# Normalisations written into the programs of the stages ahead of them, and barriers with fewer engines

### What does this kernel compute?

```python
def _layernorm(x, axis=-1, eps=1e-05):
    m = jnp.mean(x, axis=axis, keepdims=True)
    v = jnp.var(x, axis=axis, keepdims=True)
    return (x - m) / jnp.sqrt(v + eps)
...
    x = x + _L0_attn_ref(_layernorm(x, axis=-1), ...)
    x = x + _L0_xattn_ref(ctx_1024, mask_BxS2_bf1, _layernorm(x, axis=-1), ...)
    x = x + _L0_ffn_ref(_layernorm(x, axis=-1), ...)
    x = x + _L1_attn_ref(_layernorm(x, axis=-1), ...)
    ...
    x = x + _L3_ffn_ref(_layernorm(x, axis=-1), ...)
```

### What was edited?

`Norm` now takes a list of steps (`layer(src, dst)` or `rms(src, dst, eps)`), so that a double norm is one object with one set of transposes and copies. `carried(host)` gives a norm to a tail: `host.next = norm`. The tail's own methods then issue the norm's instructions between theirs, a group at a time, and the norm's own methods are empty. `tick_dve(e, t)` is one turn on VectorE: root of group t, scale of group t - 1 (a second step one or two turns later). The core of it, with the projection as the host:

```diff
+    def carried(self, host):
+        host.next, self.source = self, host.sums
...
+    def tick_dve(self, e, t):
+        for r, (kind, _, _, _) in enumerate(self.steps):
+            g = t - self.begin[r] - (0 if kind == "ln" else 1)
+            if 0 <= g < 4:
+                self.root(e, r, g)
+            g = t - self.begin[r] - (1 if kind == "ln" else 2)
+            if 0 <= g < 4:
+                self.scale(e, r, g)
...
+    def act_all(self, e, t0=0):
+        for t in range(t0, 4 + self.lag):
+            self.tick_act(e, t)
+            if t >= self.lag:
+                self.act_turned(e, t - self.lag)
...
 class Project(Stage):
+        self.done = (K.mm, (tag, "o", 3, 1))
...
     def pe(self, e):
...
                 t.then_inc(K.mm, (tag, "o", k, g))
+            if self.next is not None and self.next.lag == 1 and k >= 2:
+                self.next.pe_turn(e, k - 2)
+        if self.next is not None:
+            for k in range(2 if self.next.lag == 1 else 0, 4):
+                self.next.pe_turn(e, k)
...
     def act(self, e):
...
+            if self.next is not None and k == 2:
+                self.next.tick_act(e, 0)
+        if self.next is not None:
+            self.next.act_all(e, 1)
...
     def dve(self, e):
...
+            if self.next is not None:
+                self.next.tick_dve(e, k)
+        if self.next is not None:
+            for k in range(4, 4 + self.next.lag):
+                self.next.tick_dve(e, k)
...
 class Meet(Stage):
+    done = None
...
+    def all(self, e):
+        if self.done is None:
+            e.meet(self.K.marks, self.name)
+
+    def some(self, e):
+        if self.done is None:
+            e.meet(self.K.marks, self.name)
+        else:
+            e.wait_ge(*self.done)
...
+def follow(K, norm):
+    if K.tail is not None:
+        norm.carried(K.tail)
+        K.last.done = K.tail.done
+    return norm
```

The other hosts do the same in their own loops: `TopOne`, `FusedOut`, `ShortOut` and `dve_home` call `tick_dve` after each group's last sum and the transposes after all products; `Swiglu` and `Gelu` place the steps by hand:

```diff
 (Swiglu.dve)
             if k > 0 and f == 3:
                 summed(k - 1)
+                if self.next is not None:
+                    self.next.root(e, 0, k - 1)
         low(4 * nf - 1)
+        if self.next is not None:
+            for k in range(3):
+                self.next.scale(e, 0, k)
         summed(3)
+        if self.next is not None:
+            self.next.root(e, 0, 3)
+            self.next.scale(e, 0, 3)
 (Gelu.dve)
+            if self.next is not None:
+                self.next.root(e, 0, k)
+                if k == 2:
+                    for g in range(3):
+                        self.next.scale(e, 0, g)
+        if self.next is not None:
+            self.next.scale(e, 0, 3)
 (stages_8)
-    out = [Wait(w.ready, every_), Fill(att), Norm(K, "n8", K.X, H), Meet(K, "n8"),
-           Rms(K, "n8a", H, att.O, lambda c: l1[:, c:c + 1], 1e-5), Meet(K, "n8a"), att, Meet(K, "a8"),
-           Project(K, "o8", att.O, rows_of(w.to[:, 1536:2048]), H), Meet(K, "o8")]
+    first = follow(K, Norm(K, "n8", [layer(K.X, H), rms(H, att.O, 1e-5)], mul=lambda c: l1[:, c:c + 1], weights=w))
+    out = [Wait(w.ready, every_), Fill(att), first, Meet(K, "n8"), att, Meet(K, "a8")]
```

More of the change, by code:

```diff
@@ L378, with layer, rms, sums @@
+    def pe(self, e):
+        if self.source is None:
+            for k in range(4):
+                self.pe_turn(e, k)
+def layer(src, dst, eps=1e-5):
+    return ("ln", src, dst, eps)
+def rms(src, dst, eps):
+    return ("rms", src, dst, eps)
 class Project(Stage):
+    next = None
     def __init__(self, K, tag, O, wo, dst):
         self.K, self.tag, self.O, self.wo, self.dst = K, tag, O, wo, dst
+        self.done = (K.mm, (tag, "o", 3, 1))
+    def sums(self, e, g):
+        e.wait_ge(self.K.vv, (self.tag, "sum", g, 1))
@@ L1244, in pe @@
                 t.then_inc(K.mm, ("2 experts", n))
+        if self.next is not None:
+            for k in range(4):
+                e.wait_ge(K.vv, ("2 sum", 4 * NT - 8 + 2 * k + 1, 1))
+                self.next.pe_turn(e, k)
     def act(self, e):
@@ L3096, in dve @@
             e.tensor_tensor(v, K.PS[:, n, :].rearrange("p (k c) -> p k c", k=2), v, ALU.add).then_inc(K.vv, ("7 X", n))
+            if self.next is not None and n % 2 == 1:
+                self.next.tick_dve(e, n // 2)
+        if self.next is not None:
+            for k in range(4, 4 + self.next.lag):
+                self.next.tick_dve(e, k)
 def stages_7(K):
@@ L3263, in dve_home @@
                                            op1=ALU.add).then_inc(vv, (self.tag, "home", z, i))
+            if norm is not None and k % 2 == 1:
+                norm.tick_dve(e, k // 2)
+        if norm is not None:
+            for t in range(4, 4 + norm.lag):
+                norm.tick_dve(e, t)
 def dve_residual(K, e, tag, H):
@@ L3433, in act @@
         out(self.blocks - 1)
+        if self.next is not None:
+            self.next.act_all(e)
     def dve(self, e):
@@ L4057, in build @@
         ahead = {1: 0, 3: 2, 4: 3, 5: 4, 6: 5, 7: 6, 8: 7, 9: 8, 10: 9, 11: 10}
+        K.tail = K.last = K.early = None
         for p in phases:
@@ L4062, in build @@
                     stages += weights(K, q, q == p)
-            stages += make[p](K) + [Meet(K, ("end", p))]
+            made = make[p](K)
+            if p in (1, 11):
+                K.tail = None
+            K.last = Meet(K, ("end", p))
+            stages += made + [K.last]
         stages.append(K.end)
```

368 lines of the change are left out of this document (227 added, 141 removed).

### Where does the old version spend its time?

One profiled execution on the slowest core, in us unless ns is written; L12 is line 12 of the kernel. 1 busy time (PEld: TensorE's weight loads), 2 busy tenths in 40 slices (PEclk: granted clock), 3 DMA queues, 4 the chain that ended last, 5 costly groups with the idle time before them and its releaser, 6 DMA issues.

```text
span 6187.2 us, 76720 instructions
## 1 busy us (share of the span) xinstructions
PE 5460.8 (88%) x30116; PEld 2995.4 (48%) x30132; DVE 3983.8 (64%) x6950; ACT 2851.2 (46%) x4536; POOL 1759.2 (28%) x1903
## 2 busy tenths in 40 slices
PE   7987999999877879998998989997968878799978
PEld 4443454454544546555565653326834444333355
DVE  5666767767466579787986247773257745678632
ACT  4553444444005456656564236672135555366610
POOL 3211333333013117354554012202422122222021
PEclk9998999999788989999999879998979989799989
DMA  1000000000000000000000000003510000000033
GB/s 52 1 3 1 1 1 1 1 1 1 21 11 20 8 28 1 1 1 1 1 1 1 10 1 1 1 1 128 183 40 1 1 17 1 31 1 1 28 100 109
DMA packets 39366, 125.12 MB, mean 20 GB/s; under 512 B 5588, under 2 KB 20940, under 8 KB 32990
## 3 DMA queue, kind: packets, MB, share of 16 engines
q1 hardware_dynamic: 28206, 67.70, 3.1%
q0 software_dynamic: 10800, 52.52, 2.5%
HBM read 99.42 MB, written 24.90 MB: 20 GB/s over the span
## 4 chain that ended last, share of the span: by engine, by line


## 5 line engine op out<-in xcount | busy, mean ns | idle before, releaser
L74 PE MATMUL PS<-SC 128*128 128x128 f32 (+14 forms) x14896 | 2819.5, 428 | 168.4 <-ACT SC L80 59.4
L80 ACT ACTIVATE SC<-PS 128x1024 f32<-128x1024 f32 (+9 forms) x2553 | 1932.5, 782 | 1850.0 <-PE PS L74 1549.9
L74 PEld LDWEIGHTS PS<-SC 128*128 128x128 f32 (+6 forms) x14896 | 1220.5, 130 | 1505.7 <-issue 599.9
L95 DVE TENSOR_REDUCE SC<-PS 128x1 f32<-128x512 f32 (+5 forms) x2368 | 1516.4, 681 | 601.8 <-PE PS L74 589.6
L83 POOL TENSOR_TENSOR SC<-SC 128x1024 f32<-128x1024 f32 (+3 forms) x892 | 1190.0, 1344 | 1489.2 <-ACT SC L80 1243.6
L74 PE MATMUL PS<-AR 128*128 128x128 f32 (+6 forms) x4094 | 1129.1, 389 | 67.4 <-DVE SC L83 15.8
L77 PE MATMUL PS<-AR,SC 128*104 128x128 bf16 (+2 forms) x4660 | 532.6, 259 | 353.5 <-DVE SC L86 182.0
L74 PEld LDWEIGHTS PS<-AR 128*128 128x128 f32 (+2 forms) x4094 | 615.2, 175 | 463.1 <-issue 266.6
L74 PE MATMUL PS<-SC,AR 128*128 128x512 f32 (+6 forms) x1922 | 748.2, 514 | 47.7 <-POOL SC L83 12.8
L77 PEld LDWEIGHTS PS<-AR,SC 128*104 128x104 bf16 (+2 forms) x4660 | 413.2, 137 | 568.4 <-issue 221.5
L98 POOL CAST SC<-SC 128x256 bf16<-128x256 f32 (+2 forms) x696 | 264.1, 407 | 1269.9 <-DVE SC L83 667.1
(11 more groups left out here) (84 smaller groups left out, 2191.7 us busy)
## 6 DMA issues: line engine op xcount, KB each, us to landing
SC<-in_pk11e SPq DMA_DIRECT2D x8, 1152.0 KB
SC<-in_pk11e SPq DMA_DIRECT2D x8, 1028.0 KB, 4.9
xg<-SC SPq DMA_DIRECT2D x16, 512.0 KB, 6.7
SC<-yg SPq DMA_DIRECT2D x16, 512.0 KB, 7.8
yg<-AR SPq DMA_DIRECT2D x8, 512.0 KB, 6.5
AR<-in_pk SPq DMA_DIRECT2D x2, 1562.0 KB, 8.5
AR<-in_pk SPq DMA_DIRECT2D x2, 1538.0 KB, 12.6
AR<-in_pk SPq DMA_DIRECT2D x6, 512.0 KB, 5.0
```

What stands on the lines that cost most here:

```text
L74: return Step(self.real and self.real.matmul(*a, **k))
L80: return Step(self.real and self.real.activation(*a, **k))
L95: return Step(self.real and self.real.tensor_reduce(*a, **k))
```

### How long did it take before?

| | us | share of the span |
|---|---|---|
| median of three runs | 6193.91 | |
| the profiled execution | 6189.34 | |
| its span | 6187.2 | 100% |
| TensorE busy | 5460.8 | 88% |
| VectorE busy | 3983.8 | 64% |
| ScalarE busy | 2851.2 | 46% |
| GpSimd busy | 1759.2 | 28% |

### What happened to the run time?

Change in run time: -0.78%.

The changed kernel takes 6140.21 us (median of 4 runs, 6138.72 to 6141.55) beside 6187.97 us of the kernel before on the same chip: a ratio of 0.9922, interval 0.9905 to 0.9940, so 0.8% faster. The forecast was 6107, its range 6065 to 6150, its likeliest sign faster: the sign and the range hold, the gain is 48 us and not 86.5. In time the result misses the forecast's own band (6095 to 6120) and falls into the one that the prediction gave to a rival (6120 to 6150, fills that hold more). What made it is mostly something else, so that the time lies in the range is in part luck.

The account below looks back on a forecast made before the run. TensorE, busy 88% of the span, was taken as the bound, with its waits at stage boundaries to be won. Ten parts summed to 86.5 us, taking the median from 6193.9 to 6107.4 us; range 6065 to 6150.

Parts of the forecast that it names:

- the rival that nothing would be hidden: Engines still wait in list order, so only removed work counts: 9 us gained, 6185; chance 0.05.
- Projections with one pass: Before stages 4, 5 and the last experts: 6.8 us left behind the last sum instead of 13.8, gain 7.0 each, 21.
- Double passes: Two-pass projections before stages 1 and 11: norm work fits VectorE's idle time; gains 8 and 11 us.
- Single expert: Before stage 3: norm work fits between pairs of sums, eight PSUM banks as buffer; gain 8.5 us.
- router of 8: Router norm of stage 8, bounded by ScalarE: squares of groups 0 to 2 start early; gain 4.5 us, bounds 2 and 7.
- fused output: Before stage 8: first pass's transposes and copies go, three layer groups lie under products; gain 14.5 us, bounds 12 and 16.
- Gated feed-forward: Before stage 6: 10.2 us won, less 2.0 for the third root ahead of the low parts; gain 8.
- Gelu feed-forward: Before stage 7: 10.2 us won, but the next stage's context loads end last; gain 8.
- Two-expert and short output: Before stages 9 and 10: VectorE has almost no idle time; gain 1.5 us each, bounds -2 to 4 and -3 to 5.
- part 10: Barriers with fewer engines: they let the other parts work; by itself a barrier costs 0.1 us, counted elsewhere.
- The fill rival: No VectorE scaling gets through GpSimd's fill: some 21 us less gain, 65 in all, 6129; band 6120 to 6150, chance 0.19.
- The clock rivals: Shorter pauses keep the clock up, 25 us more won, 6082, chance 0.17; or it runs slower, 130 lost, 6237, chance 0.04.

Follow-up runs that it names:

- before again: The kernel before, unchanged, measured a second time: 6190.99 us, ratio 1.0002 to the kernel before.
- nothing carried: Changed kernel with every norm behind the full barrier again, keeping merged passes and moved casts: 6188.3 us, ratio 0.9994 to the kernel before.
- changed again: The changed kernel, unchanged, measured a second time: 6131.81 us, ratio 0.9907 to the kernel before.
- one copy more: Changed kernel with one more VectorE copy of 128 x 2048 numbers ahead of the first stage: 6136.28 us, ratio 0.9908 to the kernel before.
- square roots first: Changed kernel with ScalarE's first three square roots ahead of the norm's first copies in gated and Gelu feed-forward: 6130.32 us, ratio 0.9907 to the kernel before.
- roots moved: Changed kernel with square roots ahead of copies and stage 5's first roots one group later, third behind the last low part: 6120.82 us, ratio 0.9892.
- fill earlier: Changed kernel with GpSimd's fill begun at an earlier mark than the tail's last product or sum: 6124.11 us, ratio 0.9898 to the kernel before.
- three repairs: Changed kernel with square roots first, stage 5's roots moved, and the fill begun earlier except before stage 4: 6104.0 us, ratio 0.9860.
- 9, 10 not carried: Changed kernel with the norms before stages 9 and 10 standing behind their barriers again: 6135.63 us, ratio 0.9908 to the kernel before.
- b3_turn: Changed kernel with the projections' first eight transposes of the next norm moved behind the last product: 6132.5 us, ratio 0.9911 to the kernel before.

### Why the stages grew: roots in stage 5, and the clock

Stage 5's part is measured above: 6.1 us of waits behind the roots. The rest can be estimated with one count. In each stage I take TensorE's busy time inside the stretches with a granted clock of 0.50 (the lower level, 1.2 GHz) and halve it, which is what that level costs if a product takes twice as long there and nothing hides it. Over the thirteen stages, with what is left when it is taken off:

| run | at the lower level, halved | the rest of the stages |
|---|---|---|
| before | 207.2 | 5670.0 |
| before again | 215.2 | 5667.0 |
| nothing carried | 216.2 | 5664.3 |
| changed | 239.1 | 5673.4 |
| changed again | 222.0 | 5677.2 |
| one copy more | 234.3 | 5677.3 |
| square roots first | 233.6 | 5676.2 |
| roots moved | 217.0 | 5672.3 |
| transposes behind | 218.2 | 5673.4 |
| fill earlier | 215.3 | 5684.7 |
| three repairs | 223.3 | 5670.4 |
| 9, 10 not carried | 233.0 | 5671.6 |

The right column is nearly one number, 5664 to 5677, but for the fill's run, whose stage 3 holds the waits shown above. Inside stage 5 it is 73.4 us in the two profiles of before, with nothing carried and with the roots moved, and 79.4 to 79.6 in the others: the three roots again. In sum, then, the left column follows what else moves the stages. Of the first profile's 35.3 us of growth the count gives 31.9 to the clock, and of the second's 21.9 it gives 14.8; measured against the second profile of before it is 23.9 of 30.4 and 6.8 of 17.0.

It is an estimate, and stage by stage it can be too high. Between the two profiles of the changed program stage 0 has 12.7 us more in the count (17.1 and 4.4) and is 6.4 us longer; stage 9 has 8.1 more than before (23.1 and 15.0) and is 3.7 longer.

How far the clock's part is the change's own is not settled. Stage 0's part is not (6.4 us between two launches of one program). Stage 9's seems to come with the program: 455.0 us in four profiles whose boundaries ahead of it are the same to about 0.1 us (but for b3_turn's projections), and 450.9, 450.8, 451.7 and 449.2 in the four where something ahead was moved, its own code being the same. So are the last experts: 310.7 to 312.0 us with 12.6 to 12.8 us at the lower level halved, and 306.6 or 307.5 with 8.9 and 8.6, where nothing is carried and where the transposes stand behind. What decides which stretch is granted the lower level no run here shows, and none was made that changes the clock alone. What the runs do show is the size: the count differs by 8 us between the two profiles of the kernel before, and by 17 between the two of the changed kernel. Whether the carrying itself lowers the clock stays open.

### The prediction, step by step

- **The frame held.** TensorE's waits at the boundaries were the thing to win, VectorE did the work there, and sums left room. The boundaries gave 82.7 us, and 10.7 of them are there with nothing carried; the rival that nothing would be hidden is out.
- **Projections with one pass (7.0 each):** 8.2, 9.8 and 8.2. The 9.8 before stage 5 has the casts in it, 1.8 us, which TensorE now waits for in stage 4 (1.9): nothing, as was said. The prediction left out that one group of transposes stands ahead of the last products (1.04 us), but moving it won nothing.
- **Double passes (8 and 11):** 4.7 and 9.5. Before stage 1 the step that failed is the fill, which was counted before stage 11 and not here: begun earlier it gives back 2.4 of the 3.3 that lack. With nothing carried the merged passes were worth 1.1 before stage 1, where nothing had been counted for them, 1.9 before stage 11 and 5.6 before stage 8; the removed transposes, copies and barrier had been put at 2.3 before each of the last two.
- **Single expert (8.5), router of 8 (4.5), fused output (14.5):** 9.1, 5.6 and 13.6. Right, with 4.1 us more in the last one's fill.
- **Gated feed-forward (8, from 10.2 less 2.0):** 6.4 at the boundary less 8.0 in stage 5, a net loss of 1.6 (of it 1.9 is TensorE's longer busy time). Of the ten parts this one was sized worst. Two errors: a root was counted once, 2.0, and three stand on the path, 6.1 us; and the last sums were taken to follow the last product, while they wait for a square root behind copies. The prediction read each engine's list for what it costs, and not for who stands behind whom across three engines. With both mended the load of stage 6's weights ends last there, which was foreseen before stage 7 and not here, and which the prediction had named as a sign of being wrong.
- **Gelu feed-forward (8, loads end last):** 6.4, and the load did not end it: the same square root did. Without that wait 10.6 are won, so the bound taken from the earlier trace rows was too tight.
- **Two-expert and short output (1.5 each):** -0.2 and 1.4, inside their bounds.
- **Casts and merged passes alone:** about 4 us in time, not to be told from none. The barriers with fewer engines were not run without the carrying, so part 10's price for them is not shown.
- **The fill rival** (no scaling gets through, 21 us more) did not come to pass. Where scalings meet the fill four take 4.62 us (4.77 in the earlier trace rows) and still end before it does. Its time band was hit by other causes. The fill is nevertheless worth some 14 us: the falls of 2.4, 4.1, 3.8 and 4.8 by the earlier mark, and 2.4, 3.2, 3.8 and 4.4 in the three repairs.
- **The clock rivals** were put at "stays up" (25 won) and "goes the other way" (130 lost). By the count it went the other way, by 7 to 32 us: the right kind of loss, far from its 130. In part it lies at the starts behind the boundaries, as that rival had it: behind the first product of the last experts the granted clock is 0.50 over the first 56.0 us; before the change it was 0.57 there. In part it does not: stage 0 has no boundary ahead. The forecast itself took the clock as unchanged, and by the count that is the largest step that failed. 39.1 us lack in the gain of the first profile's span: 29.9 of them are the count outside stage 5, 6.0 are stage 5 beyond its 2.0, 5.8 the boundaries, less 2.6 by which the rest of the other stages was shorter. In the second profile about 26 lack, and 14.4 of them are the count outside stage 5.

On the fill, the Trainium skill, page "SBUF — State Buffer", section "SBUF: two separate sides", has GpSimd and a VectorE instruction in a two-port mode under an exclusive lock that is held for a whole instruction. The trace agrees if the instruction is one write of the fill and not the fill of 16: the four scalings from 1859.23 end at 1860.74, 1861.34, 1861.95 and 1863.85, each 0.14 to 0.15 us behind the end of one write (1860.59, 1861.20, 1861.81 and 1863.70). So each scaling waits for one write and gets its turn. Statistics beside the same fill took their usual time (1.40 us at 1856.95). In which mode the scalings ran no run shows.

### What carries over to other kernels?

When work is carried into the stage ahead, follow each added instruction through the lists of all engines: a small one (a square root of 0.2 us, a root of 2 us) can stand ahead of something that a product waits for, as often as the loop runs. An engine's side job that used to lie on an idle stretch, like a fill, has to be moved together with the work that now fills that stretch, to a place where nothing it holds is waited for. And split the result into boundaries and stages before explaining it: here the boundaries repeated to 0.1 us, while the clock moved untouched stages by more than several of the terms that the sum argued about.

### What was not expected of the hardware?

One program in two launches spent 456.3 and 449.9 us in its first stage, with the granted clock at 0.96 and 0.99 and the same instructions. In the first of them TensorE was at the lower level from 44.0 to 64.0 us, though it worked for 19.66 of these 20.0; in the second it was at the upper level there, with 15.25 us of work. TensorE at the lower level goes with most differences in length between the stages of twelve profiles: with half of its busy time there taken off, the stages together come to 5664 to 5677 us in all but one of them, and that one has waits in stage 3 that the trace shows.
